# Asking later for the third to sixth unit of weights and for the gate/up factors

## The diff under test

Unit 2 is asked for when all four pieces of x and the first piece of unit 0 are split. Unit 3 is asked for when a fifth piece of weights is split, that is, the first half of unit 1. Unit 4 is asked for when unit 1 is split, unit 5 when unit 2 is split. Units 6 and 7 come behind unit 5 in the same queue. The gather of the gate/up factors (`agu_raw`, 128 KB) is asked for when unit 3 is split. `split_count(u)` is the number of pieces that are split once unit u is: 4 for unit 0, 6 for unit 1, 7 for unit 2, 8 for unit 3, and 0 for a negative u.

```diff
--- before.py
+++ after.py
@@ -261,14 +261,17 @@
 
             for n, (u, a, b) in enumerate(W_PARTS):
                 c = slice(a * P, b * P)
+                if u >= 2:
+                    sp.wait_ge(x_split, len(X_PARTS))
+                    sp.wait_ge(split_done, split_count(u - 3) + 1)
                 sp.dma_start(raw_unit(u)[:, c], weights[u // 2][:, u % 2 * UNIT + a * P:u % 2 * UNIT + b * P]
                              ).then_inc(first_in[n], 16)
                 if n == 0:
                     load_x(0)
                 if n + 1 < len(X_PARTS):
                     load_x(n + 1)
-            sp.wait_ge(x_split, len(X_PARTS))
             for u in range(2 * EARLY - 2, 2 * EARLY):
+                sp.wait_ge(split_done, split_count(u - 3))
                 sp.dma_start(raw_unit(u), weights[u // 2][:, u % 2 * UNIT:(u % 2 + 1) * UNIT]
                              ).then_inc(first_in[len(W_PARTS) + u % 2], 16)
             for q in range(EARLY, N_LOADS):
@@ -312,6 +315,7 @@
             pool.wait_ge(rows_known, 1)
             gather(G_A0, a0_raw[:], a0)
             gather(G_B0, b_raw[0:GRP], b0)
+            pool.wait_ge(split_done, split_count(3))
             gather(G_AGU, agu_raw[:], agu)
             pool.wait_ge(split_done, split_count(4))
             pool.wait_ge(rows_known, 2)
```

## What the kernel has to compute

```python
x = x + (x @ W.T + b + 2.0 * (x @ A0[i]) @ B0[i])                       # 1024 -> 1024
gate = x @ Wg.T + 0.5 * (x @ Ag[j].T) @ Bg[j].T                         # 1024 -> 2752
up   = x @ Wu.T + 0.5 * (x @ Au[j].T) @ Bu[j].T
act  = silu(gate) * up
x = x + (act @ Wd.T + 0.5 * (act @ Ad[j].T) @ Bd[j].T)                  # 2752 -> 1024
x = x + (x @ B2[k].T) @ A2[k].T
x = x + (x @ B3[l].T) @ A3[l].T
```

## Where the time went without the edit

| what | value |
| --- | --- |
| median of 3 runs | 247.75 us (247.62 to 249.26) |
| the profiled execution, its own time | 246.86 us |
| its span on the page | 243.8 us (the cores: 240.1 to 244.4 us) |
| TensorE matmul busy | 230.4 us, 95% |
| VectorE busy | 162.0 us, 66% |
| ScalarE busy | 128.7 us, 53% |
| DMA | 44.42 MB, mean 182 GB/s |
| chain that ended last: matmuls | 89% |
| chain that ended last: DMA | 5% |

### Profiler output for the unedited kernel

One profiled execution on the slowest core, in us unless ns is written; L12 is line 12 of the kernel. 1 busy time (PEld: TensorE's weight loads), 2 busy tenths in 40 slices (PEclk: granted clock), 3 DMA queues, 4 the chain that ended last, 5 costly groups with the idle time before them and its releaser, 6 DMA issues.

```text
span 243.8 us, 3473 instructions; the slowest of 8 cores (240.1 to 244.4 us)
## 1 busy us (share of the span) xinstructions
PE 230.4 (95%) x1348; PEld 203.3 (83%) x1348; DVE 162.0 (66%) x255; ACT 128.7 (53%) x213; POOL 18.8 (8%) x32
## 2 busy tenths in 40 slices
PE   6479999999999999999999999999999999999981
PEld 5367889888888888888888888888988888888981
DVE  2347899589866677657888666966946565466224
ACT  3337565468755567545777546755744443433010
POOL 8400110004410100000200000000000000000000
PEclk9759999999999999999999999999999999999997
DMA  5899486617896465543497553445274446510004
GB/s 111 186 306 319 189 279 226 207 71 235 304 310 247 182 223 172 172 172 146 160 297 246 184 176 118 175 180 183 83 301 172 175 172 188 204 42 0 0 0 172
DMA packets 8767, 44.42 MB, mean 182 GB/s; under 512 B 1104, under 2 KB 2016, under 8 KB 4528
## 3 DMA queue, kind: packets, MB, share of 16 engines
q1 hardware_dynamic: 7632, 40.37, 48.5%
q0 software_dynamic: 1120, 3.84, 5.4%
HBM read 43.16 MB, written 1.05 MB: 181 GB/s over the span
## 4 chain that ended last, share of the span: by engine, by line
PE 89%; DMA 5%; SPq 2%; DVE 2%; ACT 1%; issue 0%; DVEq 0%
PE acc L774 84%; PE proj L774 5%; DMA raw<-in_weights 5%; SPq L264 1%; SPq L260 1%; DVE res L767 1%; DVE wlo L535 1%; ACT whi L338 0%; DVEq L110 0%; DVE r_uv L627 0%; ACT rows_hi L338 0%; DVE a_first L539 0%
## 5 line engine op out<-in xcount | busy, mean ns | idle before, releaser
L774 PE MATMUL acc<-x_both,whi 128*128 128x512 f32 (+1 forms) x424 | 148.4, 392 | 5.8 <-DVE x_both L535 5.8
L774 PE MATMUL acc<-x_both,wlo 128*128 128x256 f32 x408 | 115.8, 284 | 0.0
L535 DVE TENSOR_TENSOR wlo<-raw,whi 128x1024 fp32r<-128x1024 f32 (+2 forms) x76 | 88.7, 1167 | 30.2 <-ACT whi L338 30.2
L774 PEld LDWEIGHTS acc<-x_both,whi 128*128 128x128 f32 x424 | 80.0, 191 | 21.9 <-issue 6.0
L338 ACT ACTIVATE whi<-raw 128x1024 fp32r<-128x1024 f32 (+2 forms) x76 | 76.5, 1007 | 19.5 <-PE acc L774 13.4
L774 PEld LDWEIGHTS acc<-x_both,wlo 128*128 128x128 f32 x408 | 78.7, 193 | 1.3
L774 PE MATMUL acc<-act_both,whi 128*128 128x512 f32 (+1 forms) x189 | 59.6, 370 | 0.0
L774 PE MATMUL acc<-act_both,wlo 128*128 128x256 f32 x168 | 47.0, 280 | 0.0
L774 PEld LDWEIGHTS acc<-act_both,whi 128*128 128x128 f32 x189 | 34.1, 189 | 5.8
L774 PEld LDWEIGHTS acc<-act_both,wlo 128*128 128x128 f32 x168 | 31.7, 189 | 0.1
L338 ACT ACTIVATE x_both<-res 128x256 fp32r<-128x256 f32 (+2 forms) x20 | 9.2, 460 | 36.8 <-DVE res L650 16.7
(11 more groups left out here) (109 smaller groups left out, 135.4 us busy)
## 6 DMA issues: line engine op xcount, KB each, us to landing
raw<-in_weights SPq DMA_DIRECT2D x33, 1024.0 KB, 4.9
raw<-in_weights SPq DMA_DIRECT2D x4, 512.0 KB, 10.7
out_y<-res SPq DMA_DIRECT2D x3, 256.0 KB, 2.5
raw<-in_weights SPq DMA_DIRECT2D x4, 128.0 KB, 6.2
res<-in_x SPq DMA_DIRECT2D x2, 256.0 KB, 5.5
raw<-in_weights SPq DMA_DIRECT2D x2, 256.0 KB, 9.5
raw<-in_last_weights SPq DMA_DIRECT2D x1, 512.0 KB, 3.3
res<-in_x SPq DMA_DIRECT2D x1, 384.0 KB
```

What stands on the lines that cost most here:

```text
L535: return nc.vector.tensor_tensor(dst, src, hi.bitcast(F32), ALU.subtract)
L774: return pe.matmul(dst, stationary, moving, start=start, stop=stop)
```

## Measured

Change in run time: +0.85%.

In 20 runs the changed kernel took 249.18 us (median), and the kernel before took 247.22 us beside it (20 runs). The ratio is 1.0085, with a 95% interval of 1.0066 to 1.0103: slower by about 2.1 us. The profiled execution took 249.09 us, and its slowest core, core 2, spans 247.0 us. The loss of that core against before (2.6 us) arises in its first 32 us.

A forecast was written before the change was run, and what follows sets the result against it. TensorE, busy nine tenths or more from the third slice on, was taken to bound the kernel, leaving only the start to move. Of unit 2's 2.1 us, 1.2 us counted as saved, giving 246.5 us, range 244.9 to 248.2.

The forecast's parts named there:

- What bounds the kernel: From the third slice on TensorE is busy nine tenths of the time or more, so only the start can move the time.
- units 0 and 1 should land 1 to 2.5 us sooner: At the start, with the bytes of units 2, 3 and the gather out of the way, units 0 and 1 land 1 to 2.5 us sooner.
- Unit 2 at 16.7 us at the earliest: At the start, unit 2, asked for at 13.4 us, takes 3.3 us and lands 2.1 us sooner than before.
- unit 3, asked for near 15 us, lands at about 19 to 20: At the start, held-back unit 3 is asked for near 15 us and lands at about 19 to 20 us.
- The dependence itself: Ahead of the adds: r0, ready at 25.85 us for adds at 26.10, follows unit 3, which must come earlier for a gain.
- Its warning: Strongest way to the other side: late requests add latency, unit 3 lands 1 us late, r0 follows, kernel takes 248.8 us.
- Units 4 to 7 and the gather have slack: Behind the start: units 4 to 7 are needed later and have slack; the gather's bytes are taken out of the way.

## Afterwards

### Why the prediction was wrong

It forecast 246.5 us, a gain of 1.2 us; the kernel took 249.18 us, 0.85% more than the one before beside it. The main cause is the late request of unit 3. ScalarE and VectorE split unit 3 ahead of making `b_first` and `r0`, and the adds of the first layer wait for `r0`. In the profiled executions ScalarE began on unit 3 at 20.99 us instead of 19.06 in the mean of the cores, the adds began 4.96 us behind that on every core that waited for it, and TensorE stood idle for up to 3.2 us. Over all executions the span of the slowest core grew by some 1.8 us and that of the mean core by 0.8. Holding unit 3 back in the kernel before, with unit 2 and the gather left as they were, cost 1.2% (1.0088 to 1.0152; units 4 and 5, behind it in the queue, were asked for later too). Asking for it right behind unit 2 in the changed kernel, with units 4 and 5 still late, brought 1.0085 down to 1.0022. A change of under 1% was what the prediction held most likely, and it was one; the direction and the range (up to 248.2 us) were wrong.

- **What bounds the kernel** (TensorE, busy nearly all the time behind the start, so that only the start can move the end) was right: a core's span less the start of the adds was 218.1 to 219.1 us before and 218.2 to 219.8 after.
- **The step that failed first: "units 0 and 1 should land 1 to 2.5 us sooner".** It put 2.9 of the 5.2 us between x's last piece and the end of unit 1 down to units 2 and 3 and the gather, and was read from one core, the slowest. There the end of unit 1 did come 1.9 us sooner (14.77 against 16.70 us), but 1.0 of it was x's own (10.52 against 11.52; in the mean of the cores x came no sooner), and with those bytes away the stretch still took 4.25 us. In the mean of the eight cores it took 3.15 us before and 3.07 after, and the end of unit 1 didn't move (13.75 against 13.73 us), though the last piece of unit 0 came 0.7 us sooner (11.43 against 12.17). The other traces say the same: the end of unit 1 came at 13.7 to 14.7 us in the mean in three executions with units 2 and 3 asked for early, and at 13.8 to 14.9 in four with unit 2 held. From 12 to 14 us, with unit 1 still to come, the changed kernel's DMA engines were busy for 0.46 in the mean, against 1.03 before, so there unit 1 wasn't waiting for busy engines; what it waited for isn't shown.
- **Unit 2 at 16.7 us at the earliest**: it came at 16.4 to 17.9 us, 17.10 in the mean, against 14.5 to 18.8 and 16.56 before. On the slowest core it came at 16.47, close to the forecast, by two errors that cancel: it was asked for at 12.4 us and not 13.4, and took 4.1 us to land and not 3.3 (4.5 in the mean). In the mean it was no gain.
- **The step that decided: "unit 3, asked for near 15 us, lands at about 19 to 20".** The request was placed well (its issue ended at 14.4 us in the mean). The transfer was mis-sized: 4 to 5 us were allowed, where a lone 512 KB transfer near the end of the kernel takes 3.3 us, and 6.6 us were taken in the mean, 7.4 on the slowest core. With nothing asked for behind it, it still took 5.2. The Trainium skill, on the page "DMA: Bandwidth & Descriptors", section "Anatomy of one DMA — SWDGE (gpsimd) path", gives a fit of about 2.0 us plus the bytes over 436 GB/s; an estimate by it is 3.2 us for 512 KB. The lone transfer of 3.3 us agrees, though it was issued by SyncE and not by gpsimd; the 5.2 and 6.6 us at the start, with other transfers in flight, don't.
- **The dependence itself was seen**, that the adds wait for `r0` and `r0` for unit 3: the prediction said that unit 3 "may hardly come later", with `r0` ready at 25.85 us for adds at 26.10. Its warning, unit 3 1 us late and 248.8 us, is what took place on the slowest core (1.15 us late), yet the range ended at 248.2 and left it out. Beyond it lay the clock: after 3.2 idle us that core had a granted clock of 0.50 to 0.64 from 28 to 32 us, and took 1.5 us more behind the adds than before.
- **Units 4 to 7 and the gather have slack**: right. The gather moved alone gave 0.9987 (0.9966 to 1.0008), and behind the adds the slowest core's TensorE shows no wait until 241 us, where the kernel before has the same one of 1.08 us.

That the loss passes through `r0` and not through late weights as such is shown by making `b_first` and `r0` ahead of unit 3: then the changed kernel took 1.0024 and the kernel before 1.0041 of the kernel before as it was.

Three things stay open. Some 0.2% (1.0003 to 1.0041) is left when unit 3 is asked for right behind unit 2; whether that is unit 2's hold, or unit 3's remaining delay by the wait for x, wasn't separated. How much of unit 3's 5.2 us went by behind unit 2, which landed 2.7 us after unit 3 had been asked for, wasn't tried either. And why all cores got so little from 18 to 22 us (1,012 and 1,317 GB/s together, with engines shown 0.96 and 0.94 busy) isn't explained: that they ask for the same unit nearly at once is a guess that no run tested.

### What to carry to other kernels

Before a request is held back, follow not the data but the order of the engines that take it: whatever they do behind it, in program order, waits for it as well, here a chain of 4.96 us with almost no slack. A transfer asked for early hides its latency in the queue (unit 3 of the kernel before took 11 us from its request, and TensorE waited for what hung on it at most 1.03 us); price a held one by a transfer in the same crowd, not by a lone one (6.6 us here, not 3.3). Read the landings of all cores, and of more than one execution: the slowest core of one trace showed a gain for unit 1 that the mean of the cores didn't have. If a request must be late, move what doesn't need it ahead of it, but only then: the same order made the kernel with early requests 0.4% slower.

### What the runs showed of the hardware

- A DMA share near 1 isn't a rate. Core 2 of the changed kernel showed 0.95 from 18 to 20 us at 107 GB/s, and 1.00 from 24 to 26 us at 401 GB/s.
- What is asked for later may slow what was asked for before: unit 3 took 6.6 to 6.7 us from the end of its issue in three traces with units 4 and 5 asked for soon behind it, and 5.2 in the one where all cores held them until unit 3 had landed. Whether the cause lay in the core's own queue or in the other cores' traffic isn't shown.
- The granted clock isn't a matter of the idle time alone: of two cores of the changed kernel that idled 3.20 and 2.99 us, one fell to 0.50 and the other stayed at 1.00. With unit 3 held back in the kernel before, a core that had idled only 2.30 us fell to 0.50 as well.
